# Embedding two patch tiles chunk by chunk, with joint patch transfers and the constants split in two

### What is the reference?

```python
h = patches @ W                                  # (16, 36, 768) @ (768, 256)
h = concatenate([cls_tok, h], axis=1)            # 37 tokens per image, 592 in all
# attention on layernorm(h)
q, k, v, u = split(layernorm(h) @ qkvu_w.T + qkvu_b, 4)
q, k = silu(q), silu(k)
q, k = [q cos(theta n), q sin(theta n)], [k cos(theta n), k sin(theta n)]
energy = (q @ k.T) * exp(slope_rate * tril)
out = u * srmsnorm(energy @ v)
h = h + out @ out_w.T + out_b
# feed-forward: inputs quantized by their maximum, weights by channel
h = h + quant_linear(relu(quant_linear(layernorm(h), w1, b1)), w2, b2)
```

### Which lines change?

TensorE embeds tiles 0 and 1 together: each of the three chunks of slices is multiplied for tile 0 and then for tile 1. The patches of both tiles for a chunk come in one transfer, all three issued by ScalarE's queue. Of the filler matmuls after the second chunk, two are left of three. The packed constants are laid out anew: positions, triangle, theta and slopes come first, in a transfer of their own (84 columns, 42 KB) issued right after the first chunk's patches; the rest (203.5 KB) follows after the patches. The angles and masks wait for the first part, the layer norm and the transposes for the second.

```diff
-S_ID, S_RAMP, S_TRIL, S_CLS = 0, P, P + N, P + 2 * N
-N_CONST = P + 2 * N + TT
+S_RAMP, S_TRIL, S_THETA, S_SLOPE = 0, N, 2 * N, 2 * N + KD
+N_FIRST = 2 * N + KD + H
+S_ID, S_CLS = N_FIRST, N_FIRST + P
+N_CONST = N_FIRST + P + TT
...
+        def first_tiles(ap):
+
+            return ap[:, 0:2 * KF * P].rearrange("p (i c) -> p i c", i=2)
+
...
             for c in range(W_CHUNKS):
                 cut = w_chunk(c)
                 sp.dma_start(wtok[:, cut, :], w_tok[:, cut, :]).then_inc(wtok_in[c], 16)
-            cut = slice(P * W_CUTS[2], P * W_CUTS[3])
-            sp.dma_start(xraw[:, cut], patches[:, cut]).then_inc(x0_in[2], 16)
-            for i in range(1, TT):
+            for i in range(2, TT):
                 sp.dma_start(xraw[:, x_cols(i)], patches[:, x_cols(i)]).then_inc(x_in[i], 16)
...
-            for c in range(W_CHUNKS - 1):
+            for c in range(W_CHUNKS):
                 cut = slice(P * W_CUTS[c], P * W_CUTS[c + 1])
-                act.dma_start(xraw[:, cut], patches[:, cut]).then_inc(x0_in[c], 16)
-            act.dma_start(small[:, :], early).then_inc(small_in, 16)
+                act.dma_start(first_tiles(xraw)[:, :, cut], first_tiles(patches)[:, :, cut]).then_inc(x01_in[c], 16)
+                if c == 0:
+                    act.dma_start(small[:, 0:N_FIRST], early[:, 0:N_FIRST]).then_inc(first_in, 16)
+            act.dma_start(small[:, N_FIRST:N_EARLY], early[:, N_FIRST:N_EARLY]).then_inc(small_in, 16)
             nc.scalar.preload_act_table(ACT.Exp)
             act.wait_ge(consts_set, CONSTS)
-            act.wait_ge(small_in, 16)
+            act.wait_ge(first_in, 16)
...
             def ln1_stats(i):
                 n = tok(i)
+                dve.wait_ge(small_in, 16)
                 dve.wait_ge(acc_filled, acc_ready("tok", i))
...
             def angles_turns():
-                dve.wait_ge(small_in, 16)
+                dve.wait_ge(first_in, 16)
...
             for c in range(W_CHUNKS):
                 pe.wait_ge(wtok_in[c], 16)
-                pe.wait_ge(x0_in[c], 16)
-                embed(0, range(W_CUTS[c], W_CUTS[c + 1]))
+                pe.wait_ge(x01_in[c], 16)
+                for i in range(2):
+                    embed(i, range(W_CUTS[c], W_CUTS[c + 1]))
                 if c < W_CHUNKS - 1:
-                    keep_warm(B_TR, (1, 3)[c])
-            for i in range(1, 3):
-                pe.wait_ge(x_in[i], 16)
-                embed(i)
+                    keep_warm(B_TR, (1, 2)[c])
+            pe.wait_ge(x_in[2], 16)
+            embed(2)
             pe.wait_ge(small_in, 16)
             transpose_ln1(0)
```

More of the change, by code:

```diff
@@ L58 @@
 PI_SAFE = 3.1415925
[L61 to L65, removed]
-S_ID, S_RAMP, S_TRIL, S_CLS = 0, P, P + N, P + 2 * N
-N_CONST = P + 2 * N + TT
+C_QKVU, C_B1, C_B2 = 0, 4 * KD, 4 * KD + FT
+N_COLS = 5 * KD + FT
+R_CLS, R_VB, R_OB = 0, D, 2 * D
+N_ROW = 3 * D
+S_RAMP, S_TRIL, S_THETA, S_SLOPE = 0, N, 2 * N, 2 * N + KD
+N_FIRST = 2 * N + KD + H
+S_ID, S_CLS = N_FIRST, N_FIRST + P
+N_CONST = N_FIRST + P + TT
 N_EARLY = N_CONST + N_COLS + R_VB
@@ L180, in vit_block @@
         x_in = [sem(f"x_in{i}") for i in range(TT)]
-        x0_in = [sem(f"x0_in{c}") for c in range(W_CHUNKS)]
+        x01_in = [sem(f"x01_in{c}") for c in range(W_CHUNKS)]
         wtok_in = [sem(f"wtok_in{c}") for c in range(W_CHUNKS)]
@@ L184, in vit_block @@
         wo_in, w1_in, w2_in = sem("wo_in"), sem("w1_in"), sem("w2_in")
-        small_in, row_late_in = sem("small_in"), sem("row_late_in")
+        first_in, small_in, row_late_in = sem("first_in"), sem("small_in"), sem("row_late_in")
         consts_set, filler_set = sem("consts_set"), sem("filler_set")
@@ L447, in xT_high @@
                     .then_inc(xT_hi_done, 1)
-            for c in range(W_CHUNKS - 1):
+            for c in range(W_CHUNKS):
                 cut = slice(P * W_CUTS[c], P * W_CUTS[c + 1])
-                act.dma_start(xraw[:, cut], patches[:, cut]).then_inc(x0_in[c], 16)
-            act.dma_start(small[:, :], early).then_inc(small_in, 16)
+                act.dma_start(first_tiles(xraw)[:, :, cut], first_tiles(patches)[:, :, cut]).then_inc(x01_in[c], 16)
+                if c == 0:
+                    act.dma_start(small[:, 0:N_FIRST], early[:, 0:N_FIRST]).then_inc(first_in, 16)
+            act.dma_start(small[:, N_FIRST:N_EARLY], early[:, N_FIRST:N_EARLY]).then_inc(small_in, 16)
             nc.scalar.preload_act_table(ACT.Exp)
             act.wait_ge(consts_set, CONSTS)
-            act.wait_ge(small_in, 16)
+            act.wait_ge(first_in, 16)
             for hd in range(H):
                 nc.scalar.activation(mask[:, hd % 2, hd // 2, :], cst[:, S_TRIL:S_TRIL + N], ACT.Exp,
-                                     scale=rowe[:, R_SLOPE + hd:R_SLOPE + hd + 1]).then_inc(mask_done, 1)
+                                     scale=cst[:, S_SLOPE + hd:S_SLOPE + hd + 1]).then_inc(mask_done, 1)
             act.wait_ge(ang_ready, 1)
@@ L627, in angles_turns @@
             def angles_turns():
-                dve.wait_ge(small_in, 16)
+                dve.wait_ge(first_in, 16)
                 for t in range(KD):
                     ang_then(V.tensor_scalar(ang[:, 0, t, :], cst[:, S_RAMP:S_RAMP + N],
-                                             vec[:, C_THETA + t:C_THETA + t + 1], None, ALU.mult))
+                                             cst[:, S_THETA + t:S_THETA + t + 1], None, ALU.mult))
                 ang_then(V.tensor_scalar(k, a, 1.0 / 6.283185307179586, MAGIC, ALU.mult, ALU.add))
@@ L1208 @@
     consts = np.zeros((P, N_CONST), np.float32)
+    consts[:, S_THETA:S_THETA + KD] = col(L0_attn_theta)
+    consts[:, S_SLOPE:S_SLOPE + H] = np.asarray(L0_attn_slope_rate).reshape(1, H)
     consts[:, S_ID:S_ID + P] = np.eye(P)
@@ L1221 @@
         "w2": tiles(L0_ffn_w2, KD),
-        "early": np.concatenate([consts, col(L0_attn_qkvu_b), col(L0_ffn_b1), col(L0_ffn_b2), col(L0_attn_theta),
-                                 np.tile(np.asarray(L0_attn_slope_rate).reshape(1, H), (P, 1)),
+        "early": np.concatenate([consts, col(L0_attn_qkvu_b), col(L0_ffn_b1), col(L0_ffn_b2),
                                  np.tile(np.asarray(cls_tok).reshape(1, D), (P, 1))], axis=1),
```

### What does the profiler show before the change?

How to read it: one execution, slowest core, us unless ns; L and a number is a source line. 1 busy time by engine, 2 the same in 40 slices (tenths; PEclk the granted TensorE clock), 3 DMA queues, 4 the chain that set the end, 5 groups by cost and what they waited for, 6 DMA issues and landing times.

```text
span 85.3 us, 2232 instructions
## 1 busy us (share of the span) xinstructions
PE 69.5 (81%) x890; PEld 52.4 (61%) x892; DVE 55.7 (65%) x149; ACT 42.0 (49%) x72; POOL 30.2 (35%) x67
## 2 busy tenths in 40 slices
PE   3996899999889999686997899899976896675520
PEld 1461788886879999574894778688552542253310
DVE  0000856678829991389993399267968899793780
ACT  0500995757463065640242984720464499894000
POOL 6000023146620698900027522025307301399600
PEclk9999999999999999999999999999999999999999
DMA  1999999992000799103996000000000000000025
GB/s 15 297 294 375 411 388 376 407 410 88 0 0 8 146 279 230 40 12 72 243 250 131 12 0 8 0 8 0 0 0 0 8 0 0 4 0 0 0 99 185
DMA packets 5370, 10.22 MB, mean 120 GB/s; under 512 B 496, under 2 KB 3824, under 8 KB 5104
## 3 DMA queue, kind: packets, MB, share of 16 engines
q1 hardware_dynamic: 4928, 9.64, 36.5%
q10 hardware_dynamic: 432, 0.45, 1.6%
HBM read 6.53 MB, written 0.61 MB: 84 GB/s over the span
## 4 chain that ended last, share of the span: by engine, by line
PE 29%; DVE 20%; DMA 7%; POOL 5%; issue 5%; DVEq 1%; ACT 1%; SPq 1%; POOLq 0%
PE ps L917 12%; DMA rotT<-rot 7%; DVE hmx L857 7%; PE ps L1016 5%; PE ps L974 3%; DVE rot L882 3%; PE ps L1041 2%; PE ps L1006 2%; POOL rotT L425 2%; PE ps L993 2%; DVE y L888 2%; DVE rot L691 2%; POOL deq L407 1%; PE ps L1032 1%; DVE stats L742 1%
## 5 line engine op out<-in xcount | busy, mean ns | idle before, releaser
L924 PE MATMUL ps<-wtok,xraw 128*128 128x256 f32 (+1 forms) x60 | 15.5, 408 | 1.2 <-DMA xraw<-patches 1.2
L924 PEld LDWEIGHTS ps<-wtok,xraw 128*128 128x128 f32 (+1 forms) x60 | 11.3, 195 | 4.5 <-DMA wtok<-w_tok 2.8
L345 POOL TENSOR_TENSOR rstd<-veps,minus_half 128x1 f32<-128x1 f32 (+2 forms) x9 | 5.6, 622 | 19.6 <-DVE veps L608 15.9
L909 PE MATMUL ps<-filler 128*128 128x512 bf16 x30 | 9.3, 443 | 1.6 <-POOL filler L329 1.3
L574 ACT ACTIVATE rotT<-ps,deq 128x592 f32<-128x592 f32 x8 | 6.0, 854 | 2.3 <-DVE hmx L857 2.3
L345 POOL TENSOR_TENSOR rrms<-rms,minus_half 128x1 f32<-128x1 f32 (+1 forms) x4 | 2.4, 590 | 13.5 <-DVE rms L724 13.5
L1167 PE MATMUL ps<-rot,wq 128*128 128x296 bf16 x32 | 4.6, 290 | 3.0 <-DVE rot L882 1.8
L691 DVE TENSOR_TENSOR rot<-act_qk,trig 128x592 f32<-128x592 f32 x8 | 5.8, 768 | 1.6 <-ACT act_qk L490 1.6
L909 PEld LDWEIGHTS ps<-filler 128*128 128x128 bf16 x32 | 3.4, 112 | 5.0 <-issue 1.4
L630 DVE TENSOR_SCALAR ang<-small 128x37 f32<-128x37 f32 x2 | 0.5, 244 | 8.4 <-DMA small<-early 8.4
L1153 PE MATMUL ps<-q,wq 128*128 128x296 bf16 x32 | 4.9, 290 | 1.3 <-DVE q L850 0.8
(11 more groups left out here) (117 smaller groups left out, 165.4 us busy)
## 6 DMA issues: line engine op xcount, KB each, us to landing
rotT<-rot SPq DMA_DIRECT2D x8, 296.0 KB, 4.3
xraw<-patches SPq DMA_DIRECT2D x3, 384.0 KB, 7.7
wq<-w_qkvu SPq DMA_DIRECT2D x2, 512.0 KB, 8.5
w1s<-w SPq DMA_DIRECT2D x1, 1024.0 KB, 11.1
w2s<-w SPq DMA_DIRECT2D x1, 1024.0 KB, 13.3
out<-y SPq DMA_DIRECT2D x4, 148.0 KB, 1.9
v_odd<-v SPq DMA_DIRECT2D x2, 256.0 KB, 5.6
wtok<-w_tok SPq DMA_DIRECT2D x1, 384.0 KB, 6.5
```

Source lines behind the costliest of these rows:

```text
L345: return nc.gpsimd.tensor_tensor(dst, src, minus_half[0:n, 0:dst.shape[1]], ALU.pow)
L909: nc.tensor.matmul(ps[:, bank, :], filler[:, 0:P], filler[:, :], start=True, stop=True)
L924: last = nc.tensor.matmul(ps[0:n, acc_bank("tok", i), 0:D], x_tile(i)[:, k, :], wtok[:, k, :], start=k == 0, stop=k == KF - 1)
```

### How long did it take before?

| what | before |
|---|---|
| median of 3 runs (lowest, highest) | 87.67 us (86.7, 89.55) |
| the profiled execution's own time | 87.22 us |
| its span in the profile | 85.3 us |
| PE busy | 69.5 us (81%) |
| DVE busy | 55.7 us (65%) |
| ACT busy | 42.0 us (49%) |
| POOL busy | 30.2 us (35%) |
| granted clock of TensorE | 1.0 of full speed |
| chain that ended last, by engine | PE 29%, DVE 20%, DMA 7%, POOL 5%, issue 5% |

### What was expected?

Bound by the landing of patch tile 0's last three feature slices, then by TensorE. 1.3 us of passes removed, less 0.4 us for a later landing, gave a net gain of 0.9 us: 86.7 us, range 85.4 to 88.1.

### Did it help?

Change in run time: +5.1%.

| what | before | after |
|---|---|---|
| median (lowest, highest), 4 runs each | 87.71 us (86.7, 89.55) | 91.92 us (91.3, 92.32) |
| ratio, with its 95% interval | 1 | 1.0514 (1.0394 to 1.0635) |
| the profiled execution's own time | 87.22 us | 91.3 us |
| its span in the profile | 85.3 us | 89.5 us |
| mean granted clock of TensorE | 1.000 | 0.954 |

The kernel became 4.2 us slower.

The account below looks back on a forecast made before the run.

Parts of the forecast that it names:

- Issued at about the same 2.1 us, it should take between the 6.7 us of the 192 KB piece and the 7.7 us of a whole 384 KB tile: Last awaited patch piece, grown from 192 to 384 KB: landing put at 9.3 us, a loss of 0.4 us.
- 6 x 0.22 = 1.3 us removed.: Embedding: six of 30 passes after the last patch wait move ahead of it, into idle or filler time.
- So what the embedding ends earlier should reach the end nearly whole.: After the embedding: projections stand on the chain of waits for 10.07 us, so its gain should reach the end.
- TensorE waits only 0.32 us up to the last transposes: After the 30 embedding passes, 6.71 us from 8.88 us: TensorE's waiting until the last transposes, 0.32 us.
- Angles and constants counted as nothing: Angles move earlier but TensorE does not wait there; constants' second part lands by about 9.5 us; nothing counted.
- The strongest way to the other side: Joint pieces or late constants land near 10.9 us, eating the gain; kernel about 88.3 us.

### Why was the prediction wrong?

The change fetches the patches of tiles 0 and 1 in three joint pieces, one for each chunk of feature slices (128, 256 and 384 KB), all from ScalarE's queue. The main cause: there, the second and third piece compete with tiles 2 to 4 and the projection weights, which SyncE issues at the same time. They landed at 9.45 and 12.0 us. Before, the last awaited patches stood on SyncE's queue ahead of tiles 1 to 4, and had landed by 8.88 us. TensorE now waited 3.45 us for the second piece, its next eight passes ran at about half the clock (3.65 us), and tile 2's embedding ended at 18.80 us instead of 15.59. With the second and third piece issued on SyncE's queue ahead of the later tiles, and all else of the change kept, the kernel took 87.27 us, a ratio to the kernel before of 0.9989 (0.9934 to 1.0044), against 1.0514 (1.0394 to 1.0635) for the change.

- **"Issued at about the same 2.1 us, it should take between the 6.7 us of the 192 KB piece and the 7.7 us of a whole 384 KB tile": landing put at 9.3 us.** This step failed. It took 9.8 us and landed at 12.0. The sum took a duration from SyncE's queue and applied it to a transfer on ScalarE's; bytes and issue time were nearly right, the order among the bytes was not. With SyncE's later transfers held until the third piece had landed, it landed at 8.8 us from ScalarE's queue, too, with the same rows (ratio to the kernel before 0.9982, from three executions). Issued on SyncE's queue ahead of the later tiles it landed at 9.3 us, the forecast figure. The Trainium skill, page "DMA: Bandwidth & Descriptors", section "Queues, rings and completion order", says that each DMA engine consumes one queue's descriptors in ring order and takes turns between queues by packets. The landings agree with the first part: on SyncE's queue the awaited pieces came ahead of what was issued behind them. How large a turn is they don't settle: with the rows merged, 128 instead of 256 in each piece, the second and third piece still landed at 9.55 and 11.6 us.
- **The second piece was left out.** The prediction asked only when the last piece lands, and this step failed as well: the second was the one that TensorE waited for, 3.45 us, until 9.55 us, and the third chunk, which began at 13.46 us, found its piece landed 1.4 us before. The second piece was on ScalarE's queue before, too, but for tile 0 alone: 128 KB, landed near 4.5 us. With tile 1's part it has 256 KB, and it landed at 7.4 us from SyncE's queue and at 7.75 from ScalarE's with the later transfers held, so some 3 us of its delay come without the competition, and 1.7 to 2.0 us with it. Even at 7.4 us its eight passes (1.97 us) and two fillers set the start of the third chunk, at 9.80 us.
- **The clock was left out.** Behind a stretch with 0.43 us of work in 3.88 us the granted clock was 0.53, and the eight passes took 3.65 us. With TensorE kept busy through the wait by 16 more filler matmuls it stayed at 1.0, they took 1.89 us, and tile 2's embedding ended at 17.60 instead of 18.80 us: by these traces 1.2 us is the clock's, as a consequence of the late piece. The Trainium skill, page "TensorE: Matmul & The Clock Gate", section "Part 1: The HAM clock gate", says that an idle array is gated to 1.2 GHz and a busy one runs at 2.4; the passes at 0.46 us with 0.53 granted, against 0.22 us with 1.00, agree. One trace does not: with SyncE's later transfers held, the passes took 0.47 us each while the granted clock stood at 1.00.
- **"6 x 0.22 = 1.3 us removed."** This was to be the gain: six passes moved ahead of the wait. The mechanism is there: 24 passes instead of 30 follow the last piece. But it is worth only what the chunk before leaves of it. With the two pieces on SyncE's queue, tile 2's embedding ended at 15.14 us against 15.59, a gain of 0.45 us. Of that, 0.39 us reached the projections and 0.11 us the feed-forward part, and the time did not show it.
- **"So what the embedding ends earlier should reach the end nearly whole."** Right for the loss: the embedding ended 3.2 us later, the projections began 3.3 us later, the first feed-forward layer 4.0 us, and the kernel took 4.2 us longer. For the gain it was not borne out: with the two pieces on SyncE's queue, 0.3 of 0.4 us was lost behind the projections, in a gap of TensorE (0.60 against 0.33 us). The change has the same gap (0.61 us); with 0.4 us in the transfer of rotated queries and keys (6.80 against 6.38 us) it makes up the 0.7 us between the projections and the feed-forward part. The cause of neither was isolated. The reading that TensorE waits only 0.32 us up to the last transposes leaves out 0.22 us before the very last pair, at 24.86 us.
- **Angles and constants counted as nothing.** Right for TensorE: the angles began at 4.37 instead of 8.40 us, and nothing on the chain used it. The late constants, forecast by 9.5 us, landed at 14.06; VectorE's first layer norm began at 15.05 us behind TensorE, so they cost nothing here, but with the embedding 1.2 us earlier (16 more filler matmuls) VectorE did wait for them, until 14.09 us. The constants ahead shrank by 203.5 KB (245.5 to 42.0) and not by 202, which changes nothing.
- **The strongest way to the other side**, joint pieces landing late beside the later tiles, was the right one, but with 10.9 us for the landing and 88.3 us for the kernel it was too small: the last piece landed at 12.0, the second, which it did not ask about, was awaited until 9.55, and the clock came on top.

### What carries over to other kernels?

The queue from which a transfer is issued is its place in line: a piece that an engine is waiting for belongs on the queue ahead of the bulk, or the bulk is held until the piece has landed. Here the first took 87.27 us in the median, the second 88.94 (86.92 at the lowest). A duration read for a transfer on one queue says little of the same bytes on another that runs beside it; ask what is outstanding on both. When an awaited piece comes later, look also at what TensorE does meanwhile: the idle stretch can cost clock on top of the wait.

### What did the runs show of the hardware?

- Two queues in use at once got nearly equal numbers of packets, but not of bytes. From 6 to 10 us of the kernel after, with q1 for SyncE's queue and q10 for ScalarE's (packets, MB, share of the engines' time):

```profile
q1 hardware_dynamic: 375, 0.92, 62.1%
q10 hardware_dynamic: 403, 0.55, 40.6%
```

  A packet is here one row: merging ScalarE's 768 rows of patches to 384 took its packets in the whole execution from 1104 to 720. In the variant with the merged rows the numbers in the same stretch are further apart, so turns of one row each do not explain them alone:

```profile
q1 hardware_dynamic: 345, 0.87, 59.4%
q10 hardware_dynamic: 289, 0.60, 42.0%
```

- A transfer lands later than its share of the queue's bytes suggests. By 9.45 us, when the second joint piece landed, ScalarE's queue had moved 0.82 MB, though that piece and all ahead of it are only 0.44 MB (128, 42 and 256 KB): bytes issued behind it had gone before its last ones.
- Longer rows on ScalarE's queue (2 and 3 KB instead of 1 and 1.5 KB) slowed SyncE's transfers (5.1 to 6.8 us for the weights' last piece) without bringing ScalarE's second piece earlier (9.45 and 9.55 us), in one pair of traces.
- In the change the granted clock fell a second time, to 0.51 over the last 5 us of the span, where before it stayed at 1.0. The chain shows little of it: its last piece of TensorE grew from 0.31 to 0.42 us. It need not belong to the change, since the mean granted clock of the kernel before itself ran from 0.969 to 1.000 in the 13 of its 20 executions that the ratios use.
